# Placing the two near experts by two-part products over 256 columns, with row splits on VectorE and GpSimd and squares on ScalarE

## The chip, the cores and the metric

The kernel runs on one core of one Trainium2 chip. The metric is the time of one launch on the device in microseconds, the median of several runs. Engines: TensorE (PE in the rows; PEld are its weight loads), VectorE (DVE), ScalarE (ACT), GpSimd (POOL) and SyncE (SP, which here only issues transfers). Blocks, experts and slots are numbered from 0.

## The reference

The input is x, 625 rows of 512 float32. First a layer of graph attention over 20,000 edges, then a mixture of 8 experts, each with a residual:

```python
x = x + gnn(layernorm(x), edges, W, b_w, a, b_a)       # alpha-weighted sum of h[src] for each dst
xt = layernorm(x)                                      # (x - mean) / sqrt(var + 1e-5)
logits = xt @ Wr + br
G, idx = max(softmax(logits)), argmax(softmax(logits))
h1 = relu(xt @ W1[idx] + b1[idx])
y  = G * (h1 @ W2[idx] + b2[idx])
out = x + y
```

Each row needs only the expert it chose.

## The kernel before

The 625 rows are 5 blocks (NB) of 125 partitions (BP); row 125b+p lies in `rows[p, b, :]`, followed by five words (gate, token, mean, variance, 1/std). Stage 1 (0 to about 46 us) normalises x, projects it, and makes one-hot tiles of the edges. Stage 2 (to 75 us) counts the edges into a weight matrix and aggregates: `aggregate(b, k)` are float32 products, two records each, into one pair of PSUM banks per block.

The change is in what follows each block's aggregation. On VectorE, one queue in program order, the loop at the end of stage 2 does for each block b: `add_gnn(b)` (lines 838 to 868), then for the block before it `find_slot(b-1)` (892 to 904) and `place_near(b-1)` (885 to 889), then `choose(b)` (870 to 883).

- `add_gnn(b)`: the reciprocal of the denominator (835, 836), x2 = x + aggregate/denominator in one instruction over 512 columns (845), statistics of the row (848, 849), variance + eps (866), raw logits (867). The last block does it in two halves of 256 columns (858 to 865).
- GpSimd, `inv_std2(b)` (465 to 471): (variance + eps) to the power -0.5, then the shift -mean/std. `scatter_rows(b)` (476 to 482) sends the rows of the block by an indirect DMA to their slots in `xs_dram`. GpSimd's order is inv_std2(0), then for each b: inv_std2(b+1), scatter_rows(b).
- ScalarE, `normalise_row(b)` (619 to 623): xn = x2/std + shift, float32; `gate(b)` (625 to 629): exp of the logits with their sum.
- `choose(b)` waits for 1/std, makes the logits, their minimum, and `hot[b]`, the one-hot of the chosen expert.
- TensorE, `order(b)` (1279 to 1287): small bf16 products over `hot` that rank the rows within their expert. It waits for `hot` of the block.
- `find_slot(b)` turns the rank into a slot number, and `place_near(b)` writes `hot_near[b]`, 125 rows by 256 columns: the one-hot of the slot, where it is one of the 256 slots (2 x CAP) of experts 0 and 1, the near experts.
- TensorE, `place(b, i)` (1307 to 1317): for near expert i, 4 float32 products of 128 columns (8 records) that gather the rows of block b into `near_bank[i]`, transposed. `order(4)` stands after the fifth of the ten.

Then TensorE sums the overflow flags (1326), VectorE writes them to `flags` (925), TensorE waits for that, and experts 0 and 1 run from the placed rows: `copy_near(i)` on ScalarE (645 to 649) copies a bank to `xsT`, and `layer1(0)`, line 1352, starts. Experts 2 to 7 take their rows from `xs_dram`: SyncE loads them once all five scatters have landed (line 382), VectorE normalises them (941), TensorE transposes them (1339), with one expert's layer 1 (1352) and the layer 2 of the one before (1373 to 1375) in turn. Layer 2 multiplies in two parts: each operand is a rounded high part (type fp32r) and a rest (fp32r), so three one-record products with 512 columns take the place of float32's. `split_w2` (909) makes the rest of the weights on VectorE. Everything is ordered by hand-written waits on semaphores; within an engine the program order holds.

Of the kernel before, what the change touches and what calls it, by code (L numbers as in the profile page):

```python
# [5 lines left out]
F32 = mybir.dt.float32  # L6
# [4 lines left out]
ALU = mybir.AluOpType  # L11
# [4 lines left out]
D = 512  # L16
E = 20000
NE = 8
# [24 lines left out]
BUSY_START = 13  # L43
BEFORE_ORDER = 5
EVICT_AT = {3: (0, 1), 9: (2,), 10: (3,), 11: (4,), 12: (5,), 13: (6,)}
# [23 lines left out]
SPLIT_FROM = 0  # L69
NEAR = 2  # L70
WBUF = 4

# [9 lines left out]
def gnn_ffn(nc, x, src, dst, w_gnn, b_w, a, b_a, w_r, b_r, w1, b1, w2, b2, out):  # L82
    ctx = ExitStack()
    with ctx:
# [49 lines left out]
        b2_bc = ring_xs[:, NE * ROW:NE * (ROW + D)].rearrange("p (e n) -> p e n", e=NE)  # L134
        hot_near = ring_xs[0:BP, NE * (ROW + D):NE * (ROW + D) + NB * NEAR * CAP].rearrange("p (b n) -> p b n", b=NB)
        xs_n, xsT, h1T = (wexp_xsT[:, i * 2 * D:(i + 1) * 2 * D] for i in range(3))
# [33 lines left out]
        stats = sb("stats", [BP, 2, 6])  # L170
        mv = sb("mv", [BP, NB, 2])
        rstd1 = sb("rstd1", [BP, NB])
        vare = sb("vare", [BP, 2, NB])
# [129 lines left out]
        agg_half = sem("agg_half")  # L303
        agg_done = sem("agg_done")
        xn2_ready = sem("xn2_ready")
        hot_near_made = sem("hot_near_made")
        near_placed = [sem(f"near_placed{i}") for i in range(NEAR)]
        over_made = sem("over_made")
# [95 lines left out]
        def _(pool):  # L404
# [60 lines left out]
            def inv_std2(b):  # L465

                pool.wait_ge(var_ready, NB + b + 1)
                link(nc.gpsimd.tensor_tensor(rows[:, b, RSTD:RSTD + 1], vare[:, 1, b:b + 1], minus_half[:, :], ALU.pow))  # L468
                pool.sem_inc(rstd_ready, 1)
                nc.gpsimd.tensor_scalar(shift1[:, 1, b:b + 1], rows[:, b, MEAN:MEAN + 1], rows[:, b, RSTD:RSTD + 1],  # L470
                                        -1.0, ALU.mult, ALU.mult).then_inc(shift_ready, 1)
# [13 lines left out]
            def scatter_out(r):  # L485
                for e in range(NE):
# [5 lines left out]
                        oob_is_err=False).then_inc(out_written, 16)  # L492

            pool.wait_ge(fill_stored, 16)
            inv_std2(0)
            for b in range(NB):
                if b + 1 < NB:
                    inv_std2(b + 1)
                scatter_rows(0, b)
            scatter_out(0)  # L500
# [12 lines left out]
        def _(act):  # L513
# [116 lines left out]

            for b in range(NB):
                normalise_row(b)
                gate(b)

            def round_act(r):
# [8 lines left out]

                def copy_near(i):

                    act.wait_ge(near_placed[i], 1)
                    nc.scalar.copy(xsT[:, i, :, :],
                                   near_bank[i][:, :].rearrange("p (k n) -> p k n", k=KB)).then_inc(xsT_ready, 1)

                if static:
                    copy_near(0)
                    copy_near(1)
                else:
                    copy_xsT(0)
# [27 lines left out]
        def _(dve):  # L683
# [154 lines left out]
            def add_gnn(b):  # L838

                pair, rden = agg_pair[b % 2], den[:, b % 2, 1:2]  # L840
                if b < NB - 1:
# [3 lines left out]
                    nc.vector.scalar_tensor_tensor(halves, pair[0:BP, :, AGG0:AGG0 + HALF], rden, halves, ALU.mult,  # L845
                                                   ALU.add).then_inc(x2_ready, 1)
                    dve.wait_ge(x2_ready, b + 1)
                    link(nc.vector.bn_stats(stats[:, 0, :], rows[:, b, 0:D]))  # L848
                    link(nc.vector.bn_aggr(rows[:, b, MEAN:MEAN + 2], stats[:, 0, :]))
                else:  # L850
# [14 lines left out]
                    link(nc.vector.bn_aggr(rows[:, b, MEAN:MEAN + 2], stats[:, :, :].rearrange("p s c -> p (s c)")))  # L865
                nc.vector.tensor_scalar(vare[:, 1, b:b + 1], rows[:, b, VAR:VAR + 1], EPS, None, ALU.add).then_inc(var_ready, 1)  # L866
                nc.vector.scalar_tensor_tensor(raw[:, b, :], pair[0:BP, 0, 0:NE], rden, base_l[:, b, :], ALU.mult,
# [17 lines left out]
            def place_near(b):  # L885
# [3 lines left out]
                                        ALU.is_equal).then_inc(hot_near_made, 1)  # L889

            def find_slot(b):
# [35 lines left out]
            def round_dve(r, step):  # L927
# [97 lines left out]
        def _(pe):  # L1025
# [281 lines left out]

            def place(b, i):

                pe.wait_ge(hot_near_made, b + 1)  # L1310
                pe.wait_ge(xn2_ready, b + 1)
                for k in range(KB):
                    last = nc.tensor.matmul(near_bank[i][:, k * CAP:(k + 1) * CAP], xn[:, b, k * 128:(k + 1) * 128],  # L1313
                                            hot_near[:, b, i * CAP:(i + 1) * CAP], start=(b == 0 and k == 0),
                                            stop=(b == NB - 1), skip_group_check=True)
                if b == NB - 1:
                    last.then_inc(near_placed[i], 1)

            for b, i in [(b, i) for b in range(NB - 1) for i in range(NEAR)]:
                if (b, i) == (BEFORE_ORDER // NEAR, BEFORE_ORDER % NEAR):  # L1320
                    order(NB - 1)
                place(b, i)
            for i in range(NEAR):
                place(NB - 1, i)
            pe.wait_ge(over_made, 1)
            nc.tensor.matmul(over_sum, novr[:, :], ones_f[0:BP, 0:1], start=True, stop=True).then_inc(over_summed, 1)

            def round_pe(r):
# [99 lines left out]
```

## Time and profile before

| | before |
|---|---|
| median of 3 runs | 148.41 us (148.41 to 148.6) |
| the profiled execution | 148.38 us, its span 146.6 us |
| TensorE busy | 93% of the span, granted clock 0.994 of full |
| VectorE, ScalarE, GpSimd busy | 75%, 37%, 27% |

The span runs from the first to the last instruction; 1.8 us of the execution's own time lie around it. Times in rows are microseconds from the span's start unless they say ns. A matmul's duration is longer than the distance to the next, as they overlap. The idle time in square brackets is that of the engine just before the instruction, with what ended it.

### The profile page before, as it was taken

The page shows a single profiled execution, that of the slowest core. Times are in us where ns is not written, and L with a number is a line of the kernel's source. Part 1 is how long each engine was busy: PE and PEld are TensorE (multiplying, and loading weights), DVE is VectorE, ACT ScalarE, POOL GpSimd, SP SyncE. Part 2 cuts the span into 40 slices and gives each one's busy share as a digit, 9 for nine tenths or more (in the row PEclk, how much of TensorE's full clock was granted, in tenths as well). Part 3 has the DMA queues.
Part 4 walks back from the last instruction along what each step waited for, and adds up shares of the span by engine and source line. Part 5 has one row for each costly group of instructions (what it writes and reads, how often), then busy time and mean ns, then how long its engine had stood idle before and what let it go on. Part 6 is the DMA issues. An engine that isn't in the chain of part 4 may idle for free.

```text
span 146.6 us, 2687 instructions
## 1 busy us (share of the span) xinstructions
PE 136.8 (93%) x989; PEld 120.2 (82%) x989; DVE 110.2 (75%) x255; ACT 53.9 (37%) x112; POOL 39.4 (27%) x62
## 2 busy tenths in 40 slices
PE   7999999899998999999989989999999999999920
PEld 7899929678887988788879989999989898989710
DVE  0995999987787905799988364999999989867520
ACT  3253715622178600211222033373728182735000
POOL 7320708000004000225454400003260543522140
PEclk9999999999999999999999999999999999999997
DMA  4999999999930000931212225939798999110001
GB/s 114 260 312 364 236 315 390 386 387 382 378 115 7 0 0 4 420 152 34 61 51 75 62 79 187 337 87 384 276 378 269 401 304 389 52 63 27 4 34 53
DMA packets 14997, 28.70 MB, mean 196 GB/s; under 512 B 1991, under 2 KB 3219, under 8 KB 14852
## 3 DMA queue, kind: packets, MB, share of 16 engines
q1 hardware_dynamic: 13092, 25.80, 51.7%
q0 software_dynamic: 1760, 2.58, 5.7%
q8 instruction: 10, 0.16, 0.4%
q10 hardware_dynamic: 128, 0.10, 0.3%
q14 instruction: 7, 0.06, 0.1%
HBM read 23.78 MB, written 5.51 MB: 200 GB/s over the span
## 4 chain that ended last, share of the span: by engine, by line
PE 72%; DVE 15%; issue 4%; ACT 2%; DMA 2%; POOL 1%; DVEq 0%; POOLq 0%
PE pair L1352 20%; PE pair L1130 8%; PE pair L1178 7%; PE pair L1313 6%; PE pair L1373 5%; PE pair L1375 5%; PE pair L1374 5%; PE pair L1207 3%; PE pair L1098 2%; DVE rows L845 2%; DMA edge_i<-in_src_dram 2%; DVE stats L848 2%; PE pair L1339 2%; PE pair L1050 2%; DVE wexp_xsT L771 1%
## 5 line engine op out<-in xcount | busy, mean ns | idle before, releaser
L1352 PEld LDWEIGHTS pair<-wexp_xsT,w_sb 128*128 128x128 f32 x256 | 29.6, 192 | 1.1 <-issue 0.6
L1352 PE MATMUL pair<-wexp_xsT,w_sb 128*128 128x128 f32 x256 | 29.8, 275 | 0.5 <-DVE flags L925 0.5
L489 POOL DMA_INDIRECT out_dram<-ring_xs x8 | 15.7, 1965 | 43.2 <-DVE ring_xs L972 43.2
L751 DVE TENSOR_TENSOR ring_xs<-iota_b,key_d 125x1260 bf16<-125x1260 bf16 (+3 forms) x32 | 22.6, 759 | 1.5 <-PE pair L1178 1.2
L1207 PE MATMUL pair<-hx,wt_fill 125*125 125x265 f32 (+1 forms) x100 | 23.1, 387 | 0.0
L1207 PEld LDWEIGHTS pair<-hx,wt_fill 125*125 125x125 f32 x100 | 18.4, 188 | 2.9
L909 DVE TENSOR_TENSOR w_lo<-w_sb,w_hi 128x2048 fp32r<-128x2048 f32 x8 | 18.3, 2289 | 2.6 <-ACT w_hi L614 2.6
L1130 PE MATMUL pair<-wg,xnT 128*125 128x256 f32 (+1 forms) x80 | 19.7, 393 | 0.0
L614 ACT CAST w_hi<-w_sb 128x2048 fp32r<-128x2048 f32 x8 | 15.1, 1898 | 12.2 <-PE pair L1375 12.2
L1130 PEld LDWEIGHTS pair<-wg,xnT 128*125 128x125 f32 x80 | 14.4, 188 | 2.5 <-ACT xnT L530 0.2
L1178 PEld LDWEIGHTS pair<-ring_xs 125*126 125x126 bf16 x194 | 12.4, 138 | 1.3 <-DVE hx L784 0.6
L1373 PE MATMUL pair<-w_hi,h_hi 128*128 128x512 f32 x32 | 13.3, 417 | 0.0
L622 ACT ACTIVATE xn<-rows,shift 125x512 f32<-125x512 f32 x5 | 4.1, 813 | 25.2 <-POOL shift L470 25.2
L1178 PE MATMUL pair<-ring_xs 125*126 125x114 bf16 (+22 forms) x194 | 12.7, 221 | 0.5 <-DVE hx L784 0.5
L1375 PE MATMUL pair<-w_hi,h_lo 128*128 128x512 f32 x32 | 12.7, 397 | 0.0
L1374 PE MATMUL pair<-w_lo,h_hi 128*128 128x512 f32 x32 | 12.6, 394 | 0.0
L1313 PE MATMUL pair<-ring_xs,xn 125*128 125x128 f32 x80 | 9.4, 277 | 0.0
L1313 PEld LDWEIGHTS pair<-ring_xs,xn 125*128 125x128 f32 x80 | 9.1, 192 | 0.0
L972 DVE SCALAR_TENSOR_TENSOR ring_xs<-pair,ring_xs 128x512 f32<-128x512 f32 x8 | 6.0, 748 | 3.3 <-PE pair L1375 3.3
L761 DVE SCALAR_TENSOR_TENSOR wt_fill<-wexp_xsT,pair 125x500 f32<-125x500 f32 x7 | 4.3, 666 | 5.3 <-PE pair L1178 5.3
L468 POOL TENSOR_TENSOR rows<-vare,minus_half 125x1 f32<-125x1 f32 x5 | 2.8, 561 | 20.0 <-DVE vare L866 20.0
L435 POOL TENSOR_TENSOR rstd<-vare,minus_half 125x1 f32<-125x1 f32 x5 | 4.5, 898 | 13.2 <-DVE vare L708 13.2
(145 smaller groups left out, 194.9 us busy)
## 6 DMA issues: line engine op xcount, KB each, us to landing
w_sb<-in_L_ffn_W_dram SPq DMA_DIRECT2D x16, 1024.0 KB, 11.2
xs_dram<-wt_fill SPq DMA_DIRECT2D x1, 2068.0 KB, 13.4
ring_xs<-xs_dram SPq DMA_DIRECT2D x8, 258.5 KB, 5.0
ring_xs<-in_L_ffn_b_dram SPq DMA_DIRECT2D x1, 2048.0 KB, 6.9
rows<-in_x_dram SPq DMA_DIRECT2D x5, 224.0 KB, 7.1
wg<-in_L_gnn_W_dram SPq DMA_DIRECT2D x2, 512.0 KB, 6.1
wt_fill<-in_L_gnn_b_w_dram SPq DMA_DIRECT2D x1, 250.0 KB
rows<-in_x_dram SPq DMA_DIRECT2D x1, 130.0 KB
```

The lines of the kernel that those rows point to most:

```text
L489: pool.indirect_dma_start(out=out, out_offset=bass.IndirectOffsetOnAxis(ap=xs[:, e, TOK:TOK + 1].bitcast(U32), axis=0), in_=xs[:, e, 0:D], ...
L614: nc.scalar.copy(w2_hi[e % 2][:, :, :], w2_sb[:, e % WBUF, :, :]).then_inc(w2_hi_made, 1)
L751: ins = nc.vector.tensor_tensor(to[:, :, c0:c0 + w].rearrange("p c (w t) -> p c w t", t=2), iota_b[0:CH, i0:i0 + w].rearrange("p (w t) -> ...
L909: nc.vector.tensor_tensor(w2_lo[:, e % WBUF, :, :], w2_sb[:, e % WBUF, :, :], w2_hi[e % 2][:, :, :].bitcast(F32), ALU.subtract).then_inc(w ...
L1130: last = nc.tensor.matmul(h_bank[i % 3][0:BP, 0:at.stop - at.start], xnT[:, k, b * BP:(b + 1) * BP], wg[:, k, at], start=(k == 0), stop=(k ...
L1178: ins = nc.tensor.matmul(count_bank[g][0:SW, c0 - g * GW:c1 - g * GW], ring[0:CH, s, 0:SW], ring[0:CH, s, SW + c0 - lo:SW + c1 - lo], star ...
L1207: return nc.tensor.matmul(to, wt[:, k, b * BP:(b + 1) * BP], hx[:, k, at], start=(k == 0), stop=(k == NB - 1))
L1313: last = nc.tensor.matmul(near_bank[i][:, k * CAP:(k + 1) * CAP], xn[:, b, k * 128:(k + 1) * 128], hot_near[:, b, i * CAP:(i + 1) * CAP], ...
L1352: last = nc.tensor.matmul(to, w1_sb[:, e % WBUF, k, f * 128:(f + 1) * 128], xsT[:, e % 2, k, :], start=(k == 0), stop=(k == KB - 1))
L1373: nc.tensor.matmul(to, hi, w_hi, start=(f == 0), stop=False)
L1374: nc.tensor.matmul(to, hi, w2_lo[:, e % WBUF, f, :], start=False, stop=False)
L1375: last = nc.tensor.matmul(to, h1_lo[:, e % 2, f, :], w_hi, start=False, stop=(f == KB - 1))
```

## The change

The products of `place` serve both near experts at once, with one record each: a row block's `xn` is split into `xn_hi` (a copy to fp32r, on ScalarE) and `xn_lo` (the rest), and both multiply the 256 columns of `hot_near`. The rest is made on VectorE for blocks 0 to 2 and on GpSimd for blocks 3 and 4. For blocks 0 to 3 the statistics of x2 change: VectorE's addition gives the row sum as well, ScalarE squares the centred row with its sum, and GpSimd adds eps. The bank holds both experts' columns of two k blocks; ScalarE copies one bank and VectorE the other, and layer 1 of expert 0 waits for both. Two runs of filler products (`keep_busy`) stand before and after `order(4)`.

```diff
@@ gpsimd
             def inv_std2(b):
-                pool.wait_ge(var_ready, NB + b + 1)
+                if b < NB - 1:
+                    pool.wait_ge(squares2_ready, b + 1)
+                    link(nc.gpsimd.tensor_scalar(vare[:, 1, b:b + 1], rows[:, b, VAR:VAR + 1], 1.0 / D, EPS, ALU.mult, ALU.add))
+                else:
+                    pool.wait_ge(var_ready, NB + 1)
                 link(nc.gpsimd.tensor_tensor(rows[:, b, RSTD:RSTD + 1], vare[:, 1, b:b + 1], minus_half[:, :], ALU.pow))
...
+            def low_row(b):
+                pool.wait_ge(xn_hi_ready, b + 1)
+                nc.gpsimd.tensor_tensor(xn_lo[:, b, :], xn[:, b, :], xn_hi[:, b, :].bitcast(F32),
+                                        ALU.subtract).then_inc(xn_lo_ready, 1)
             for b in range(NB):
+                if b >= LOW_ON_DVE and b + 1 < NB:
+                    pool.wait_ge(xn_lo_ready, b)
+                    low_row(b)
                 if b + 1 < NB:
                     inv_std2(b + 1)
+                else:
+                    low_row(b)
                 scatter_rows(0, b)
@@ scalar
+            def squares_of_row(b):
+                act.wait_ge(mean2_ready, b + 1)
+                nc.scalar.activation(xn[:, b, :], rows[:, b, 0:D], ACT.Square, bias=rows[:, b, MEAN:MEAN + 1], scale=-1.0,
+                                     accum_out=rows[:, b, VAR:VAR + 1]).then_inc(squares2_ready, 1)
+            def high_row(b):
+                act.wait_ge(xn2_ready, b + 1)
+                nc.scalar.copy(xn_hi[:, b, :], xn[:, b, :]).then_inc(xn_hi_ready, 1)
             for b in range(NB):
+                if b < NB - 1:
+                    squares_of_row(b)
                 normalise_row(b)
+                high_row(b)
                 gate(b)
...
-                def copy_near(i):
-                    act.wait_ge(near_placed[i], 1)
-                    nc.scalar.copy(xsT[:, i, :, :],
-                                   near_bank[i][:, :].rearrange("p (k n) -> p k n", k=KB)).then_inc(xsT_ready, 1)
+                def copy_near():
+                    act.wait_ge(near_placed[0], 1)
+                    nc.scalar.copy(xsT[:, :, 0:2, :], near_bank[0][:, :].rearrange("p (k s n) -> p s k n", k=2, s=2)).then_inc(
+                        xsT_ready, 1)
@@ vector, add_gnn of blocks 0 to 3
                     nc.vector.scalar_tensor_tensor(halves, pair[0:BP, :, AGG0:AGG0 + HALF], rden, halves, ALU.mult,
-                                                   ALU.add).then_inc(x2_ready, 1)
+                                                   ALU.add, accum_out=sums[:, b:b + 1]).then_inc(x2_ready, 1)
                     dve.wait_ge(x2_ready, b + 1)
-                    link(nc.vector.bn_stats(stats[:, 0, :], rows[:, b, 0:D]))
-                    link(nc.vector.bn_aggr(rows[:, b, MEAN:MEAN + 2], stats[:, 0, :]))
+                    nc.vector.tensor_scalar(rows[:, b, MEAN:MEAN + 1], sums[:, b:b + 1], 1.0 / D, None,
+                                            ALU.mult).then_inc(mean2_ready, 1)
...
             def find_slot(b):
-                dve.wait_ge(gates_exp, b + 1)
-                nc.vector.reciprocal(rows[:, b, GATE:GATE + 1], gsum[:, b:b + 1])
...
+                nc.vector.scalar_tensor_tensor(slot_f[:, b:b + 1], rank[:, b:b + 1], emin[:, b:b + 1], over[:, b:b + 1],
+                                               ALU.add, ALU.add).then_inc(slot_f_ready, 1)
+                dve.wait_ge(gates_exp, b + 1)
+                nc.vector.reciprocal(rows[:, b, GATE:GATE + 1], gsum[:, b:b + 1])
                 nc.vector.scalar_tensor_tensor(slot_i[:, b:b + 1], rank[:, b:b + 1], emin[:, b:b + 1], over[:, b:b + 1],
                                                ALU.add, ALU.add).then_inc(slots_ready, 1)
-                nc.vector.scalar_tensor_tensor(slot_f[:, b:b + 1], rank[:, b:b + 1], emin[:, b:b + 1], over[:, b:b + 1],
-                                               ALU.add, ALU.add).then_inc(slot_f_ready, 1)
...
                     find_slot(b - 1)
                     place_near(b - 1)
+                if 1 <= b <= LOW_ON_DVE:
+                    low_row(b - 1)
                 choose(b)
...
                     dve.sem_inc(xs_n_ready, NEAR)
+                    dve.wait_ge(near_placed[1], 1)
+                    nc.vector.tensor_copy(xsT[:, :, 2:4, :],
+                                          near_bank[1][:, :].rearrange("p (k s n) -> p s k n", k=2, s=2)).then_inc(xsT_ready, 1)
                     split_w2(0)
@@ tensor
+            def place(b):
                 pe.wait_ge(hot_near_made, b + 1)
-                pe.wait_ge(xn2_ready, b + 1)
+                pe.wait_ge(xn_lo_ready, b + 1)
                 for k in range(KB):
+                    to = near_bank[k // 2][:, k % 2 * NEAR * CAP:(k % 2 + 1) * NEAR * CAP]
+                    nc.tensor.matmul(to, xn_hi[:, b, k * 128:(k + 1) * 128], hot_near[:, b, :], start=(b == 0 and k % 2 == 0),
+                                     stop=False, skip_group_check=True)
+                    last = nc.tensor.matmul(to, xn_lo[:, b, k * 128:(k + 1) * 128], hot_near[:, b, :], start=False,
                                             stop=(b == NB - 1), skip_group_check=True)
+                    if b == NB - 1 and k % 2 == 1:
+                        last.then_inc(near_placed[k // 2], 1)
+            for b in range(NB - 1):
+                place(b)
+            keep_busy(3, l1_bank[0][0])
+            order(NB - 1)
+            keep_busy(5, l1_bank[0][0])
+            place(NB - 1)
...
                 def layer1(e):
-                    pe.wait_ge(xsT_ready, n(e))
+                    pe.wait_ge(xsT_ready, max(n(e), NEAR) if static else n(e))
```

`low_row` on VectorE is the same subtraction as on GpSimd, with the same wait.

## Rows read from the trace of the kernel before

**Rows 1.** The page's chain that ended last, by engine.
```profile
PE 72%; DVE 15%; issue 4%; ACT 2%; DMA 2%; POOL 1%; DVEq 0%; POOLq 0%
```

**Rows 2.** The chain in order of time, 75 to 94 us: start, length, what.
```profile
75.32 0.24 DVE hot L882
...
80.57 0.37 PE pair L1286 x4
...
81.00 4.57 PE pair L1313 x40
...
86.17 7.38 PE pair L1352 x64
```

**Rows 3.** Timeline of VectorE, block 2: start, length, line, operation, tiles, count.
```profile
66.48 0.15 DVE L835 TENSOR_SCALAR den<-pair 125x1 f32<-125x1 f32 x1
...
66.87 0.75 DVE L845 SCALAR_TENSOR_TENSOR rows<-pair,den,rows 125x512 f32<-125x512 f32 x1
...
69.64 0.35 DVE L888 TENSOR_SCALAR ring_xs<-iota_g,slot_f 125x256 f32<-125x256 f32 x1
69.91 0.22 DVE L874 SCALAR_TENSOR_TENSOR lg<-raw,rows,minus_br 125x8 f32<-125x8 f32 x1
...
70.96 0.15 DVE L835 TENSOR_SCALAR den<-pair 125x1 f32<-125x1 f32 x1
```

**Rows 4.** Timelines of VectorE and GpSimd, block 0: from the variance to the choice.
```profile
59.92 0.15 DVE L866 TENSOR_SCALAR vare<-rows 125x1 f32<-125x1 f32 x1
...
60.22 0.57 POOL L468 TENSOR_TENSOR rows<-vare,minus_half 125x1 f32<-125x1 f32 x1 [12.45 <-DVE vare L866]
...
60.94 0.23 DVE L874 SCALAR_TENSOR_TENSOR lg<-raw,rows,minus_br 125x8 f32<-125x8 f32 x1 [0.73 <-POOLq L469]
```

**Rows 5.** Groups of ScalarE by shape: line, operation, tiles, count | busy us, mean ns.
```profile
L524 ACT ACTIVATE xn<-rows,mv 125x512 f32<-125x512 f32 x5 | 3.6, 725 | 0.0
...
L628 ACT ACTIVATION_READ_ACCUMULATOR gate_e<-lg,lmin 125x1 f32 x5 | 0.9, 186 | 0.0
...
L614 ACT CAST w_hi<-w_sb 128x2048 fp32r<-128x2048 f32 x8 | 15.1, 1898 | 12.2 <-PE pair L1375 12.2
```

**Rows 6.** Timelines of GpSimd and VectorE where the two run together.
```profile
14.78 1.05 POOL L435 TENSOR_TENSOR rstd<-vare,minus_half 125x1 f32<-125x1 f32 x1 [5.98 <-DVE vare L708]
...
14.62 1.43 DVE L751 TENSOR_TENSOR ring_xs<-iota_b,key_d 125x1260 bf16<-125x1260 bf16 x2
...
69.62 0.42 POOL L470 TENSOR_SCALAR shift<-rows 125x1 f32<-125x1 f32 x1 [0.21 <-DVE slot_i L901]
```

**Rows 7.** Groups of VectorE, GpSimd and TensorE by shape.
```profile
L966 DVE TENSOR_TENSOR h_lo<-wexp_xsT,h_hi 128x512 fp32r<-128x512 f32 x8 | 5.5, 693 | 0.8
...
L972 DVE SCALAR_TENSOR_TENSOR ring_xs<-pair,ring_xs 128x512 f32<-128x512 f32 x8 | 6.0, 748 | 3.3 <-PE pair L1375 3.3
...
L453 POOL TENSOR_TENSOR base_l<-hx,std 125x40 f32<-125x40 f32 x1 | 0.3, 255 | 20.2 <-DVE hx L784 20.2
...
L1207 PE MATMUL pair<-hx,wt_fill 125*125 125x256 f32 x50 | 14.2, 379 | 0.0
```

**Rows 8.** The chain in order of time, one product of layer 2.
```profile
93.55 0.23 PE pair L1373
```

**Rows 9.** Timelines, block 4: normalised rows, scatter of block 3, one-hot of slots.
```profile
79.52 0.81 ACT L622 ACTIVATE xn<-rows,shift 125x512 f32<-125x512 f32 x1 [4.03 <-POOL shift L470]
...
79.95 1.26 POOL L480 DMA_INDIRECT xs_dram<-rows,slot_i  x1 [0.47 <-issue]
...
81.93 0.35 DVE L888 TENSOR_SCALAR ring_xs<-iota_g,slot_f 125x256 f32<-125x256 f32 x1
```

**Rows 10.** Timelines, expert 2's rows: last scatter, normalising, transposes.
```profile
82.68 1.19 POOL L480 DMA_INDIRECT xs_dram<-rows,slot_i  x1 [1.47 <-DVE slot_i L901]
...
91.86 0.54 DVE L941 TENSOR_SCALAR wexp_xsT<-ring_xs 128x512 f32<-128x512 f32 x1
...
94.78 0.60 PE L1339 MATMUL pair<-ident,wexp_xsT 128*128 128x128 f32 x4
```

More of the change, by code:

```diff
@@ L43 @@
 BUSY_START = 13
-BEFORE_ORDER = 5
 EVICT_AT = {3: (0, 1), 9: (2,), 10: (3,), 11: (4,), 12: (5,), 13: (6,)}
@@ L70 @@
 NEAR = 2
+LOW_ON_DVE = 3
 WBUF = 4
@@ L134, in gnn_ffn @@
         b2_bc = ring_xs[:, NE * ROW:NE * (ROW + D)].rearrange("p (e n) -> p e n", e=NE)
-        hot_near = ring_xs[0:BP, NE * (ROW + D):NE * (ROW + D) + NB * NEAR * CAP].rearrange("p (b n) -> p b n", b=NB)
+        hot_near = over("ring_xs", NE * (ROW + D), "hot_near", [BP, NB, NEAR * CAP])
+        xn_hi = over("wexp_xsT", 0, "xn_hi", [BP, NB, D])
+        xn_lo = over("xn", 0, "xn_lo", [BP, NB, D])
         xs_n, xsT, h1T = (wexp_xsT[:, i * 2 * D:(i + 1) * 2 * D] for i in range(3))
@@ L171, in gnn_ffn @@
         mv = sb("mv", [BP, NB, 2])
+        sums = sb("sums", [BP, NB])
         rstd1 = sb("rstd1", [BP, NB])
@@ L304, in gnn_ffn @@
         agg_done = sem("agg_done")
+        mean2_ready = sem("mean2_ready")
+        squares2_ready = sem("squares2_ready")
         xn2_ready = sem("xn2_ready")
+        xn_hi_ready = sem("xn_hi_ready")
+        xn_lo_ready = sem("xn_lo_ready")
         hot_near_made = sem("hot_near_made")
-        near_placed = [sem(f"near_placed{i}") for i in range(NEAR)]
+        near_placed = [sem(f"near_placed{i}") for i in range(2)]
         over_made = sem("over_made")
@@ L643, in copy_xsT @@
                                    xsT_bank[e % 2][:, :].rearrange("p (k n) -> p k n", k=KB)).then_inc(xsT_ready, 1)
-                def copy_near(i):
-                    act.wait_ge(near_placed[i], 1)
-                    nc.scalar.copy(xsT[:, i, :, :],
-                                   near_bank[i][:, :].rearrange("p (k n) -> p k n", k=KB)).then_inc(xsT_ready, 1)
+                def copy_near():
+                    act.wait_ge(near_placed[0], 1)
+                    nc.scalar.copy(xsT[:, :, 0:2, :], near_bank[0][:, :].rearrange("p (k s n) -> p s k n", k=2, s=2)).then_inc(
+                        xsT_ready, 1)
                 if static:
-                    copy_near(0)
-                    copy_near(1)
+                    copy_near()
                 else:
@@ L865, in add_gnn @@
                     link(nc.vector.bn_aggr(rows[:, b, MEAN:MEAN + 2], stats[:, :, :].rearrange("p s c -> p (s c)")))
-                nc.vector.tensor_scalar(vare[:, 1, b:b + 1], rows[:, b, VAR:VAR + 1], EPS, None, ALU.add).then_inc(var_ready, 1)
+                    nc.vector.tensor_scalar(vare[:, 1, b:b + 1], rows[:, b, VAR:VAR + 1], EPS, None,
+                                            ALU.add).then_inc(var_ready, 1)
                 nc.vector.scalar_tensor_tensor(raw[:, b, :], pair[0:BP, 0, 0:NE], rden, base_l[:, b, :], ALU.mult,
@@ L889, in place_near, with low_row @@
                                         ALU.is_equal).then_inc(hot_near_made, 1)
+            def low_row(b):
+                dve.wait_ge(xn_hi_ready, b + 1)
+                nc.vector.tensor_tensor(xn_lo[:, b, :], xn[:, b, :], xn_hi[:, b, :].bitcast(F32),
+                                        ALU.subtract).then_inc(xn_lo_ready, 1)
             def find_slot(b):
-                dve.wait_ge(gates_exp, b + 1)
-                nc.vector.reciprocal(rows[:, b, GATE:GATE + 1], gsum[:, b:b + 1])
                 dve.wait_ge(hot_ready, b + 1)
@@ L1306, in _ @@
             order(NB - 2)
-            def place(b, i):
+            def place(b):
                 pe.wait_ge(hot_near_made, b + 1)
-                pe.wait_ge(xn2_ready, b + 1)
+                pe.wait_ge(xn_lo_ready, b + 1)
                 for k in range(KB):
-                    last = nc.tensor.matmul(near_bank[i][:, k * CAP:(k + 1) * CAP], xn[:, b, k * 128:(k + 1) * 128],
-                                            hot_near[:, b, i * CAP:(i + 1) * CAP], start=(b == 0 and k == 0),
+                    to = near_bank[k // 2][:, k % 2 * NEAR * CAP:(k % 2 + 1) * NEAR * CAP]
+                    nc.tensor.matmul(to, xn_hi[:, b, k * 128:(k + 1) * 128], hot_near[:, b, :], start=(b == 0 and k % 2 == 0),
+                                     stop=False, skip_group_check=True)
+                    last = nc.tensor.matmul(to, xn_lo[:, b, k * 128:(k + 1) * 128], hot_near[:, b, :], start=False,
                                             stop=(b == NB - 1), skip_group_check=True)
[L1316 to L1324, printed above, removed]
+                    if b == NB - 1 and k % 2 == 1:
[6 more added lines that the diff above has]
+            place(NB - 1)
             pe.wait_ge(over_made, 1)
```

## The prediction

> **What bounds the kernel now.** I read the page's chain by engine first: TensorE has 72% of it and VectorE 15% [rows 1]. The chain in order of time then says where the two change places. From layer 1 of expert 0 at 86.17 on, every piece is a TensorE product and nothing waits, so whatever moves the start of layer 1 moves the end by as much, as long as that holds. Before it, up to 75.56, the pieces are VectorE's, which writes `hot` for one block after the other; then TensorE ranks and places: order(4) begins at 80.57, right behind `hot[4]`, and from 81.00 five placements take 4.57 us, to 85.57 [rows 2]. The four others and a first run of five (76.00 to 80.57, the same 40 records and 4.57 us) were hidden behind VectorE's block 4. So three quantities set the start of layer 1: when `hot[4]` is there, what stands between it and the last placement, and what follows that.
>
> Third comes VectorE's timeline of a block: block 2 runs from 66.48 to 70.96 without a wait, a period of 4.48 us, and choose(2) itself begins 3.43 us after the block's start and takes 1.05 [rows 3]. Block 0 shows the other limit, the trip over GpSimd: VectorE's variance ends at 60.07, GpSimd starts 0.15 later, its power takes 0.57, and VectorE goes on 0.15 after that, having idled 0.73 [rows 4]. In blocks 1 to 3 this trip was covered by VectorE's own work. That cover is what the change spends.
>
> **The change part by part.**
>
> *The trip for 1/std, blocks 0 to 3.* Offsets count from the block's first VectorE instruction. The addition starts at 0.39 and takes 0.75 [rows 3], to 1.14. The two statistics instructions go (about 0.94 us of VectorE). Reading out the row sum is new on VectorE; ScalarE's read-out of such a sum takes 0.19 [rows 5], so it lies between 0 and 0.19, and I take 0.06 because it overlaps. The mean is a one-column instruction of 0.15, as the variance was [rows 4]: 1.35. ScalarE follows after about 0.04; its centring instruction has the square's form (512 columns, bias from a column, fixed scale) at 0.725 [rows 5]; with the read-out, half overlapped, the sum is there at 2.21. GpSimd starts 0.15 later, at 2.36, with the added scaling of one column (0.31, as its shift takes when nothing disturbs it) and its completion wait of 0.21 [rows 6]; then the power, 0.57, and 0.15 back: 3.60. Block 0 needs 3.14 now (57.80 to 60.94), so it loses 0.46.
>
> For blocks 1 to 3 this alone gives 3.60 + 1.05 = 4.65 instead of 4.48: +0.17 each. VectorE's own queue is not the limit: without the statistics and with the gate's reciprocal and `slot_i` behind `slot_f`, the one-hot of slots starts at 2.12 (3.16 before), and the split of the row before, 512 columns from two SBUF tensors, 0.69 by the like instruction [rows 7], runs from 2.40 to 3.09. So the split does lie in a gap. But GpSimd's two small instructions fall into just that stretch, and the trace shows what this costs: at 14.78 the power took 1.05 instead of 0.57 beside VectorE's one-hots from 14.62, and ended 0.50 after the first of those two (0.72 each); a shift that began 0.02 before a one-hot of slots took 0.42 and ended 0.05 after it [rows 6]. The same here: the scaling waits for the one-hot of slots (to 2.52), the power starts at 2.73, is held by the split and ends at 3.09 + 0.50 = 3.59; VectorE chooses at 3.74, and the period is 4.79: +0.31 a block. If the scaling too is held until the split ends, it is 3.14, then 3.35 + 0.57 + 0.15 = 4.07 and +0.64 a block. I take +0.31, with +0.17 and +0.64 as ends. `hot[4]` therefore comes 0.46 + 3 x 0.31 = 1.39 later (0.97 to 2.38).
>
> The Trainium skill (SBUF — State Buffer, on the port pair that VectorE and GpSimd share) speaks against these splits: a VectorE instruction with two SBUF inputs and a GpSimd instruction that reads SBUF exclude each other, and whichever starts second is blocked until the first has finished. By that rule the period would be the 4.79 above; the held power of the rows agrees. Its other half, VectorE blocked by GpSimd, is a rival below.
>
> *TensorE before `hot[4]`.* order(0) waits some 0.4 for `hot[0]`, order(3) about 1.4 more than now, which costs nothing by itself. Then four placements of 8 products and 3 fillers. A one-record product with 512 columns comes every 0.23 [rows 8]; with 256 I take half, 0.117 (the float32 records with 128 columns, two of four passes, come at 0.114, so weight loads don't forbid it). 4 x 0.94 + 0.69 = 4.4, from 77.4 to 81.9: just hidden behind `hot[4]` at 81.9. If the products cost more, this shows at once: twice the price is +3.8 here. The last two splits, on GpSimd, don't hold these placements unless one takes over 2 us.
>
> *From `hot[4]` to the last placement.* Three ways, all with the 1.39. (a) TensorE: order(4) from 81.96 to 82.39, five fillers of 0.23: 83.5. (b) VectorE: the one-hot of slots ends at 82.28 now [rows 9]: 83.67. (c) ScalarE and GpSimd: the normalised row ends at 80.33 + 1.39 = 81.72; 0.06 for the wait; the high part lies between a quarter of the 1.90 us of 2048 columns and the centring's 0.725 [rows 5]; I take 0.62: 82.40, and either end is covered, for GpSimd is busy with the scatter of block 3 (79.95 + 1.39, 1.26 long [rows 9]) until 82.60. Its subtraction of 512 columns is in no row. From below it is VectorE's 0.69; from above 40 columns in 0.255, scaled by columns, is 3.3 [rows 7]. The one-column read-and-write instructions of GpSimd take 0.2 to 0.3, so most of those 0.255 are fixed; nearer the lower end, I take 1.1: 83.7. The placement starts at 83.77. Seven distances of 0.117 and a last duration of 0.39 (0.379 for 256 float32 columns [rows 7]) end it at 84.98, against 85.57 now: -0.59. With 0.69 for the subtraction way (b) decides, and nothing is won; with 3.3 it costs 2.2.
>
> The Trainium skill (GPSIMD Engine Reference, Performance versus the Vector engine) has a measured 4497 ns for a float32 tensor_tensor of 2048 columns; in proportion that is an estimate of 1.12 us here, and the sum would stay as it is. No row shows it.
>
> *Behind the placement.* From 85.57 to 86.17 there are 0.60 now [rows 2]: overflow product, VectorE's cast, TensorE's start. Layer 1 waited for one ScalarE copy that ended at 85.29, hidden. Now it waits for both, and VectorE's stands behind its cast, at about 0.31 after the placement: 85.29. It reads PSUM; between 0.54 (a one-source SBUF instruction of 512 columns [rows 10]) and 0.75 (two sources, one PSUM [rows 7]) I take 0.65. With 0.1 for TensorE: 86.04. This step costs 0.46. Queued behind it is only the split of the weights, needed 7 us later. ScalarE's copy has its bank two products early and ends first.
>
> *Sum.* 1.39 later by `hot[4]`; from there 3.02 to the placement's end where now it is 5.00 to 5.08 (about -1.98); +0.46 behind it: 86.04 against 86.17, -0.13. The profiled execution's own time is 148.38 us (span 146.6 and 1.8 around it), 0.03 under the median of 148.41. 148.38 - 0.13 = 148.25; I say 148.2. A gain of 0.1% can't be told from none: below 0.2%, about 0.3 us, the measurement shows nothing.
>
> **The rivals.**
>
> *The trip is short.* The small GpSimd instructions slip between VectorE's, as a shift with 0.27 us beside a one-hot that started 0.05 later did; read-outs overlap; period at most 4.65, less if waits are shorter. `hot[4]` comes 0.97 later or sooner, and the time is 147.8, down to 147.4. For it: my offsets decide by tenths. Against: the held power, seen in three of the five early blocks (1.05, 1.06, 1.05).
>
> *The shared path costs more: slower.* Place: GpSimd's subtraction of block 4, from about 82.6. VectorE's `slot_f` (82.9), with two SBUF inputs, and the one-hot behind it come second and wait until 83.7; the one-hot then ends at 84.4 instead of 83.67, +0.65. It decides if GpSimd starts before VectorE is past `slot_f`. With it, or with the scaling held in blocks 1 to 3 (+1.0), the time is 148.8 to 149.3; I say 149.0. For it: the exclusion was seen in one direction. Against: no row shows VectorE held; its second one-hot at 15.3 was not. By the skill's rule above (SBUF — State Buffer) it goes this way.
>
> *Expert 2's rows come late.* Behind the subtraction the last scatter starts near 84.2 instead of 82.68, so the rows land up to 1.6 later than now. They are normalised at 91.86 and used at 94.78 [rows 10]: 2.9 less 0.54, so 2.4 of cover. Hidden; 0 to 0.5 if more is lost. Inside the range.
>
> *TensorE's clock falls.* It idles about 1.4 us before order(3) and 1.0 before layer 1, where it idled under 0.6; the granted clock is 0.994 over the span, so no row shows a fall. One layer 1 at half the clock is +3.6: 151.8.
>
> *The change doesn't do what it says.* A product of 256 columns still makes four passes (0.45): about +10 us; or Square needs a table load in each block: 1.28 us each, twice a block, on the trip. 156 or more. Against: the 512-column products of the same type run in one pass, Identity and Exp alternate now without a load.
>
> **How the numbers follow.** The sum as worked out, 147.95 to 148.7: 0.34 (of it 0.07 below 148.1, 0.24 within 0.3 us of now, 0.03 above). Short trip: 0.31, of it 0.02 no change. Costs more on the shared path: 0.28. Clock: 0.04. Passes or tables: 0.03. Faster 0.36, same 0.26, slower 0.38. The range takes in both ends of the trip and the usual values of the subtraction: 147.4 to 149.4; the sum's own is 147.9 to 148.7. Its 3.3 us end lies outside.
>
> **What would show it.** VectorE's period of blocks 1 to 3 at 4.79 (4.65 or less: no exclusion; 5.1: both held); a power of 0.8 to 0.9 us beside a split; GpSimd's subtraction near 1.1; placement products 0.117 apart; the copy on VectorE 0.65; layer 1 at 86.0; then no idle TensorE until the end. A start of layer 1 before 85.6 or after 86.8, or a gap after it, makes the forecast wrong.

## The result and the profile after

The changed kernel is slower, by 0.6%: 149.37 us median (149.06 to 149.69, 4 runs) against 148.42 (4 runs as well), a ratio of 1.0061 with a 95% interval of 1.0036 to 1.0086. A second series of 6 runs, `e11` below, gave 149.39 and 1.0051 (1.0031 to 1.0071). The forecast was 148.2, no change that can be told from none, with a range up to 149.4: the time lies just inside its upper edge, on the side that had been given 0.38. The profiled execution took 149.06 us with a span of 147.3, 0.68 above the one before.

The chain of the changed kernel in order of time, where the kernel before has [rows 2] (start, length, what):

```profile
76.82 0.23 DVE hot L918
...
80.47 0.36 DVE hot_near L924
...
80.88 0.39 PE pair L1361
...
82.10 0.67 PE pair L1077 x6
82.77 0.18 PE pair L1333 x4
...
83.55 0.56 DVE slot_f L941
...
84.30 0.28 DVE hot_near L924
...
84.62 0.39 PE pair L1361
...
86.14 0.70 DVE wexp_xsT L1023
86.89 7.19 PE pair L1401 x62
```

Layer 1 starts at 86.89 instead of 86.17, and beyond the 86.8 that the forecast had named as a sign of being wrong. That is the whole 0.7 us of the span: behind it TensorE again has no gap. Read upward from there, the chain passes VectorE's copy, the last placement (84.62), the one-hot of slots and `slot_f` of block 4, order(4) (L1333), the three fillers (L1077) and the placement of block 3 (80.88), and arrives at the one-hot of slots of block **3** at 80.47. `hot[4]` itself, ready at 81.88, is not in it. TensorE's timeline has the starts themselves (a piece of the chain starts only where the one before it ended):

```profile
80.88 0.39 PE L1361 MATMUL pair<-hot_near,xn_hi 125*128 125x256 f32 x1 [0.46 <-DVE hot_near L924]
...
81.94 0.83 PE L1077 MATMUL pair<-ones_f 128*128 128x128 f32 x6
82.60 0.35 PE L1333 MATMUL pair<-hot,ones_b 125*125 125x8 bf16 x4
```

VectorE's timeline of block 2, where the kernel before has [rows 3]:

```profile
67.11 0.15 DVE L870 TENSOR_SCALAR den<-pair 125x1 f32<-125x1 f32 x1
...
67.50 0.75 DVE L880 SCALAR_TENSOR_TENSOR rows<-pair,den,rows 125x512 f32<-125x512 f32 x1
68.17 0.08 DVE L880 DVE_READ_ACCUMULATOR rows<-pair,den,rows 125x1 f32 x1
...
69.21 0.35 DVE L924 TENSOR_SCALAR hot_near<-iota_g,slot_f 125x256 fp32r<-125x256 f32 x1
69.47 0.68 DVE L930 TENSOR_TENSOR xn_lo<-xn,xn_hi 125x512 fp32r<-125x512 f32 x1
71.01 0.23 DVE L910 SCALAR_TENSOR_TENSOR lg<-raw,rows,minus_br 125x8 f32<-125x8 f32 x1 [0.85 <-POOLq L480]
...
72.10 0.15 DVE L870 TENSOR_SCALAR den<-pair 125x1 f32<-125x1 f32 x1
```

The period is 4.99 us (4.48 before): the split does lie in a gap of VectorE, and VectorE still idles 0.85 behind it, waiting for GpSimd. The timelines of GpSimd and VectorE in the same kernel show why, and they show what happens at the end:

```profile
69.39 0.82 POOL L476 TENSOR_SCALAR vare<-rows 125x1 f32<-125x1 f32 x1 [0.82 <-ACT xn L644]
...
74.37 0.19 POOL L476 TENSOR_SCALAR vare<-rows 125x1 f32<-125x1 f32 x1 [1.10 <-ACT xn L644]
74.64 1.11 POOL L479 TENSOR_TENSOR rows<-vare,minus_half 125x1 f32<-125x1 f32 x1
...
82.81 1.27 POOL L508 TENSOR_TENSOR xn_lo<-xn,xn_hi 125x512 fp32r<-125x512 f32 x1
...
74.62 0.69 DVE L930 TENSOR_TENSOR xn_lo<-xn,xn_hi 125x512 fp32r<-125x512 f32 x1
...
83.36 0.15 DVE L940 TENSOR_SCALAR over<-rank 125x1 f32<-125x1 f32 x1
83.55 0.56 DVE L941 SCALAR_TENSOR_TENSOR slot_f<-rank,emin,over 125x1 f32<-125x1 f32 x1
```

The one-column scaling takes 0.82 in block 2 (0.83 in block 1) where it takes 0.19 in block 3; there the power takes 1.11 instead of 0.57. The long scaling ends just behind VectorE's split (69.47 + 0.68 = 70.15, the scaling 70.21). The long power began 0.02 after a split and ends 0.44 behind it (75.31, 75.75); by itself it takes 0.57. At the end it is the other way about: `slot_f`, one column, takes 0.56 instead of 0.22 and ends 0.03 after GpSimd's subtraction (84.08). `over`, beside the same subtraction, takes its usual 0.15; it reads one tensor in SBUF, `slot_f` two and a column besides.

The start of VectorE's block 0 differs between the profiled executions (57.79 to 58.52), for the same kernel too: 57.79 in the change, 58.30 in `e11`. It comes from far ahead: TensorE's 26 opening records take 4.84 us in the one and 5.79 in the other. So below I compare the distance from that start to the start of layer 1: 28.37 us in the kernel before (57.80 to 86.17), 29.10 in the change.

### The profile page after: what moved, and what is told of

Read it like the earlier page. It is cut to its first block, busy times and chain, and to the rows that moved or that the text cites. A ratio compares the mean times of both kernels' runs of the same rounds, so it can differ in the third digit from the quotient of the medians.

```text
span 147.3 us, 2653 instructions
## 1 busy us (share of the span) xinstructions
PE 135.1 (92%) x965; PEld 117.7 (80%) x965; DVE 109.1 (74%) x255; ACT 59.7 (41%) x124; POOL 43.3 (29%) x68
## 4 chain that ended last, share of the span: by engine, by line
PE 67%; DVE 15%; ACT 4%; issue 4%; POOL 4%; DMA 2%; DVEq 0%; POOLq 0%
PE pair L1401 20%; PE pair L1177 8%; PE pair L1225 7%; PE pair L1422 5%; PE pair L1424 5%; PE pair L1423 5%; PE pair L1254 3%; PE pair L1145 2%; ACT xn L644 2%; DMA edge_i<-in_src_dram 2%; DVE rows L880 2%; POOL rows L479 2%; PE pair L1388 2%; PE pair L1077 2%; PE pair L1097 2%
## 5 line engine op out<-in xcount | busy, mean ns | idle before, releaser
L500 POOL DMA_INDIRECT out_dram<-ring_xs x8 | 14.6, 1828 | 42.5 <-DVE ring_xs L1016 42.5
L1077 PE MATMUL pair<-ones_f 128*128 128x128 f32 x56 | 9.0, 322 | 1.0 <-POOL ones_f L420 1.0
L1077 PEld LDWEIGHTS pair<-ones_f 128*128 128x128 f32 x56 | 8.3, 233 | 1.1 <-POOL ones_f L420 1.0
L703 ACT ACTIVATE wexp_xsT<-pair,b1T 128x128 f32<-128x128 f32 x16 | 5.8, 365 | 5.4 <-PE pair L1401 5.4
```

Of the source, the lines that this page charges most:

```text
L500: pool.indirect_dma_start(out=out, out_offset=bass.IndirectOffsetOnAxis(ap=xs[:, e, TOK:TOK + 1].bitcast(U32), axis=0), in_=xs[:, e, 0:D], ...
L1077: nc.tensor.matmul(bank[:, 0:128], ones_f[:, :], ones_f[:, :], start=True, stop=True, skip_group_check=True)
```

## The experiments

The theory: **GpSimd and VectorE exclude each other** where VectorE reads two SBUF tensors or writes the wide one-hot, in both directions, and this, not the added work, is what the change pays with. Rivals: the late order(4) alone; a trip over ScalarE that is too long by itself.

**Ends of the chain: no three fillers (e1), block 4's split on VectorE (e2), both (e3).**

```diff
 e1:         for b in range(NB - 1):
                 place(b)
-            keep_busy(3, l1_bank[0][0])
             order(NB - 1)
 e2, VectorE:
                 choose(b)
+            dve.wait_ge(xn_lo_ready, NB - 1)
+            low_row(NB - 1)
             find_slot(NB - 1)
 e2, GpSimd:
                     inv_std2(b + 1)
-                else:
-                    low_row(b)
                 scatter_rows(0, b)
```

> The change without its three filler products ahead of order(4). order(4) then runs at about 81.95 instead of 82.60, directly behind the placement of block 3. Theory 'held slot': the trace of the changed kernel has slot_f at 83.55 for 0.56 us, ending 0.03 after GpSimd's subtraction (82.81 to 84.08), so VectorE is held by GpSimd; slot_f starts near 82.9 here, still behind the subtraction's start, ends at 84.1 all the same, and the time changes by less than 0.1 us. Rival 'late rank': slot_f was slow by itself and the late order(4) alone is the cause; then the one-hot of slots, and the time, come 0.65 us earlier.

> The change with the split of block 4 on VectorE, between choose(4) and find_slot(4), in VectorE's wait of 1.3 us for the ranks; GpSimd has no subtraction of block 4. Theory 'held slot': slot_f takes 0.22 instead of 0.56, the placement starts 0.34 earlier, layer 1 at about 86.55, the time 0.3 to 0.4 us less. Also the last scatter no longer stands behind the subtraction. Rival 'late rank': no change within 0.1 us, as the subtraction was hidden behind the fillers and the one-hot.

> Both edits. Theory 'held slot': the split on VectorE ends at about 83.15, where the ranks are there since 82.5; slot_f is not held; the one-hot of slots ends near 84.2 as with the split on VectorE alone, so 0.3 to 0.4 us less than the change, the fillers being covered by the split. Rival 'late rank': 0.65 us less than the change.

Measured, distance to layer 1: e1 29.09 (58.52 to 87.61), e2 28.73, e3 28.74. VectorE and GpSimd in e1:

```profile
83.54 1.27 POOL L508 TENSOR_TENSOR xn_lo<-xn,xn_hi 125x512 fp32r<-125x512 f32 x1
...
83.67 1.17 DVE L941 SCALAR_TENSOR_TENSOR slot_f<-rank,emin,over 125x1 f32<-125x1 f32 x1
```

and VectorE in e2:

```profile
82.55 0.69 DVE L928 TENSOR_TENSOR xn_lo<-xn,xn_hi 125x512 fp32r<-125x512 f32 x1 [0.67 <-ACT xn_hi L648]
83.55 0.22 DVE L939 SCALAR_TENSOR_TENSOR slot_f<-rank,emin,over 125x1 f32<-125x1 f32 x1
```

In e1 `slot_f` starts 0.61 earlier (against the block's start) and takes 1.17 instead of 0.56: it ends with GpSimd's subtraction again, and the 0.6 won ahead of it is gone. That is the test between the theory and "late rank": a start that moves and an end that stays. With the subtraction off GpSimd (e2), the same instruction takes 0.22 and layer 1 comes 0.37 earlier. Both edits together give no more: VectorE's split, which waits for the high part, now ends where the late order(4) had let VectorE go on (it takes up the ranks 25.36 us after its block 0 began in e2 and in e3). So the hold alone is worth 0.37. The late order(4) is covered twice, by the hold in e1 and by the split in e3, and no run here shows what it is worth alone.

The medians say less than the distances: e2 149.06 (ratio to before 1.0032, 1.0014 to 1.005), e3 149.59 (1.0055, 1.0033 to 1.0077), e1 150.02 (1.0111, 1.0077 to 1.0144). So e2 came out as expected (0.3 less than the change), while e1, expected within 0.1 of the change, and e3, expected 0.3 to 0.4 below it, missed in the median. Part of this goes with the clock. Without the three fillers some executions have a lower mean granted clock: e3's three at 0.976 to 0.977 took 150.04 to 150.68, its others (0.985 to 0.996) 148.35 to 149.75, and e1's two at 0.977 took 150.76 and 151.14; all of e2's twelve lie at 0.985 or above. This is taken up by e9. But e1's four others (0.995 to 0.997) took 149.79 to 150.14, also more than the change. In the profiled one of them the excess lies ahead of the edit, in the start of block 0 (58.52 against 57.79); for the rest the cause stays open.

**Ahead of `hot[4]`: the splits moved forward (e4).**

```diff
                     nc.vector.tensor_scalar(rows[:, b, MEAN:MEAN + 1], sums[:, b:b + 1], 1.0 / D, None,
                                             ALU.mult).then_inc(mean2_ready, 1)
+                    if 1 <= b <= LOW_ON_DVE:
+                        low_row(b - 1)
...
-                if 1 <= b <= LOW_ON_DVE:
-                    low_row(b - 1)
                 choose(b)
```

> The change with VectorE's splits of blocks 0 to 2 moved forward: directly behind the mean, while ScalarE squares and GpSimd has nothing to read, instead of behind the one-hot of slots. Theory 'shared path': GpSimd's scaling (0.82 in blocks 1 and 2) and power (1.11 in block 3) go back to 0.19 and 0.57; the period of blocks 1 to 3 falls from 4.93 to about 4.4 us, hot[4] comes 1.6 us earlier (80.3), and the time is 1.4 to 1.7 us less than the change, below the kernel before. Rival 'trip': the trip over ScalarE and GpSimd is long by itself and the holds only fill waiting: the period stays above 4.8 and the time within 0.3 us of the change. Rival 'TensorE': the aggregation (4.6 us a block) takes over at once, gain 0.8 us at most.

147.26 us, ratio 0.9917 (0.9888 to 0.9946): 2.1 us less than the change, by the move of one call, and more than the 1.4 to 1.7 expected. Between the profiled executions it is 1.8 (147.23 and 149.06). GpSimd and VectorE, block 2 of e4:

```profile
68.77 0.19 POOL L476 TENSOR_SCALAR vare<-rows 125x1 f32<-125x1 f32 x1 [0.82 <-ACT xn L644]
69.05 0.57 POOL L479 TENSOR_TENSOR rows<-vare,minus_half 125x1 f32<-125x1 f32 x1
...
66.50 0.15 DVE L870 TENSOR_SCALAR den<-pair 125x1 f32<-125x1 f32 x1
...
67.74 0.68 DVE L932 TENSOR_TENSOR xn_lo<-xn,xn_hi 125x512 fp32r<-125x512 f32 x1
...
69.77 0.23 DVE L912 SCALAR_TENSOR_TENSOR lg<-raw,rows,minus_br 125x8 f32<-125x8 f32 x1 [0.23 <-POOLq L480]
...
70.86 0.14 DVE L870 TENSOR_SCALAR den<-pair 125x1 f32<-125x1 f32 x1
```

The split (67.74 to 68.42) now lies under ScalarE's square, while GpSimd has nothing to do. Scaling 0.19, power 0.57; the period is 4.36 (the rivals had 4.8 and 4.6), `hot[4]` comes at 80.11, the distance is 27.30. GpSimd's scaling starts as long after the block's start as in the change (2.27, there 2.28), and the period is shorter by what the scaling is shorter, 0.63. The instructions are the same, only their meeting is gone: the 1.8 us of the distance were the exclusion.

**One part at a time: statistics as before (e7), squares alone (e8).** e7 puts `bn_stats`, `bn_aggr` and the variance back in `add_gnn`, and takes `squares_of_row` and GpSimd's scaling out. e8 keeps these and takes the placement, its order and both copies from the kernel before:

```diff
 e7:
-                                                   ALU.add, accum_out=sums[:, b:b + 1]).then_inc(x2_ready, 1)
+                                                   ALU.add).then_inc(x2_ready, 1)
                     dve.wait_ge(x2_ready, b + 1)
-                    nc.vector.tensor_scalar(rows[:, b, MEAN:MEAN + 1], sums[:, b:b + 1], 1.0 / D, None,
-                                            ALU.mult).then_inc(mean2_ready, 1)
+                    link(nc.vector.bn_stats(stats[:, 0, :], rows[:, b, 0:D]))
+                    link(nc.vector.bn_aggr(rows[:, b, MEAN:MEAN + 2], stats[:, 0, :]))
```

> The change with the statistics of x2 as before (two statistics instructions on VectorE, no squares on ScalarE, no scaling on GpSimd); splits, placement, fillers and copies as in the change. VectorE's own queue then sets the period: 4.48 less 0.10 plus 0.63 for the split, 5.0 us, against 4.93 measured in the change. Theory 'shared path': the squares gained nothing there, because what they saved on VectorE came back as held GpSimd instructions; time within 0.3 us of the change. Rival 'the squares are the loss': the trip over ScalarE costs more than it saves; then this kernel is 1 us faster than the change.

> The squares alone: statistics by ScalarE and GpSimd and slot_f ahead of the gate's reciprocal, as in the change, but the float32 placement, the order of its products and both ScalarE copies as before; no splits, no fillers. Theory 'shared path': without splits nothing holds GpSimd; the period is the trip's, about 4.3 us in blocks 1 to 3 (4.48 before) and 4.39 in block 0 (4.20 before); hot[4] 0.4 us earlier than before, time about 0.4 us less than the kernel before. Rival 'the squares are the loss': the period is 4.8 or more without any split, and the time over the kernel before by 0.6 or more.

e7: 149.42 us, ratio 1.0055 (1.0033 to 1.0077), distance 29.02, period 4.96 to 4.99. e8: 148.2 us, 0.9978 (0.9953 to 1.0002), distance 28.05, 0.32 under the kernel before, period 4.33 to 4.38. The time of e8 can't be told from the kernel before; the distance and the period can. So the trip over ScalarE is not long by itself. e8 also shows the one-hot of slots without a split behind it:

```profile
68.81 0.21 POOL L474 TENSOR_SCALAR vare<-rows 125x1 f32<-125x1 f32 x1 [0.82 <-ACT xn L631]
```

The scaling that began during the one-hot took 0.21 to 0.23 in its three blocks, where it took 0.82 with the split behind: it is the split that costs.

And in the change the squares are worth nothing, 0.08 us of the distance in the wrong direction: they shorten VectorE's block and the hold gives it back. In e7 the exclusion is there as well, but it hits the shift, off the path:

```profile
70.11 0.97 POOL L477 TENSOR_SCALAR shift<-rows 125x1 f32<-125x1 f32 x1 [0.21 <-POOL rows L475]
...
70.01 0.35 DVE L918 TENSOR_SCALAR hot_near<-iota_g,slot_f 125x256 fp32r<-125x256 f32 x1
70.27 0.68 DVE L924 TENSOR_TENSOR xn_lo<-xn,xn_hi 125x512 fp32r<-125x512 f32 x1
```

GpSimd's instruction starts behind the one-hot and is let through only behind the split that follows it (70.95), not between the two.

**Towards the best: block 4's split (e5), both copies on ScalarE (e6), order(4) first (e10).** e5 is e4 with e2's edit. e6 adds:

```diff
+                    act.wait_ge(near_placed[1], 1)
+                    nc.scalar.copy(xsT[:, :, 2:4, :], near_bank[1][:, :].rearrange("p (k s n) -> p s k n", k=2, s=2)).then_inc(
+                        xsT_ready, 1)
...
-                    dve.wait_ge(near_placed[1], 1)
-                    nc.vector.tensor_copy(xsT[:, :, 2:4, :],
-                                          near_bank[1][:, :].rearrange("p (k s n) -> p s k n", k=2, s=2)).then_inc(xsT_ready, 1)
```

> The splits of blocks 0 to 2 directly behind the mean, and the split of block 4 on VectorE between choose(4) and find_slot(4); fillers kept. Theory 'shared path': the two gains add, since one is ahead of hot[4] and one behind it. hot[4] at 80.1 as with the early splits alone, slot_f 0.22 instead of 0.57, the last placement from 82.5 instead of 82.84, layer 1 at 84.75: 0.35 us below the early splits alone, some 1.7 us below the kernel before. Rival: the split on VectorE now is itself last (GpSimd's scatter or the high part arrives late) and nothing is added.

> The same, with both banks copied by ScalarE, one after the other, none by VectorE. VectorE's copy cost 0.69 and began 0.15 behind the cast; ScalarE's second copy begins at the end of the placement and takes 0.58, so layer 1 starts 0.25 us earlier than without this edit, unless the first copy on ScalarE (its bank is done 0.46 before) still runs: then 0.1 to 0.2. Rival: layer 1 waits for the overflow flag anyway (0.30 behind the cast), gain 0.4 at most.

> The fastest so far (early splits, block 4's split on VectorE, both copies on ScalarE) with order(4) ahead of the placement of block 3, three fillers instead of five behind that, and on VectorE find_slot(4) and the one-hot of slots ahead of the split of block 4. Theory 'late rank': order(4) then starts at hot[4] instead of 0.7 behind it; the one-hot of slots comes first and the split (its input is there 0.75 after hot[4]) last; the last placement starts about 2.35 us after hot[4] instead of 2.5; gain 0.1 to 0.2 us. Rival: the split decides in both orders; nothing.

e5: 147.15 us, 0.9897 (0.9874 to 0.992), distance 26.95: the two gains add (0.35 of distance on e4; the medians, 0.1 apart, don't resolve it). e6: 146.76 us, 0.9874 (0.9851 to 0.9897), distance 26.58, 0.37 less; ScalarE's second copy overlaps the end of the first, so more than the 0.25 expected:

```profile
83.41 0.59 ACT L682 COPY wexp_xsT<-pair 128x512 f32<-128x512 f32 x1 [2.31 <-PE pair L1363]
83.89 0.59 ACT L685 COPY wexp_xsT<-pair 128x512 f32<-128x512 f32 x1
```

e10: 146.94 us, 0.9894 (0.9871 to 0.9916), distance 26.64: nothing gained, as its rival had it; `slot_f` starts 0.62 earlier than in e6, but the split, last now, ends where the one-hot ended. e6 is the fastest, some 1.9 us (1.3%) under the kernel before.

**The fillers (e9).** e5 without `keep_busy(3, ...)` and `keep_busy(5, ...)`.

> The kernel with the early splits and the split of block 4 on VectorE, without both runs of fillers (3 ahead of order(4), 5 behind). In the profiled execution nothing should change by more than 0.1 us in where layer 1 starts, since VectorE sets the last placement (26.95 us from VectorE's first instruction of block 0 to layer 1, with the fillers). Theory 'clock': TensorE idles 1.5 us more between its placements, and the mean granted clock of the executions, 0.98 to 0.996 with fillers, is at 0.98 or below in more of them; median 0.5 to 1.5 us above the kernel with the fillers. Rival: fillers do nothing here; median within 0.3 us.

149.58 us, ratio 1.0062 (1.0038 to 1.0085), against e5's 147.15: 2.4 us for eight small products that compute nothing, more than the 0.5 to 1.5 expected. Which of the two groups counts was not tried on this kernel. Here the profiled execution itself shows the fall, against what was expected of it. Busy times by stretch (stretch: length; TensorE, its weight loads, VectorE, ScalarE, GpSimd with instruction counts; granted clock, DMA share, GB/s):

```profile
80.00:82.00 2.00, 0.61 (x8) 0.46 (x6) 1.26 (x8) 0.93 (x4) 0.98 (x1) 1.00 0.15 30
82.00:84.00 2.00, 1.50 (x8) 1.43 (x8) 0.51 (x4) 0.59 (x1) 0.90 (x1) 0.73 0.31 94
84.00:86.00 2.00, 1.07 (x7) 0.81 (x6) 1.62 (x3) 0.00 (x0) 0.29 (x1) 0.50 0.29 65
...
89.00:90.00 1.00, 1.00 (x8) 1.00 (x7) 0.00 (x0) 0.91 (x4) 0.00 (x0) 0.62 0.50 85
90.00:92.00 2.00, 2.00 (x21) 2.00 (x20) 0.72 (x3) 0.23 (x1) 0.00 (x0) 1.00 0.98 315
```

TensorE had idled 1.89 us ahead of its last placement. The granted clock falls to 0.50, the lower level of 1.2 GHz, stays there through 84 to 89 and is back at 2.4 GHz by 90. In e5, with the fillers, it is 1.00 in all of these stretches. From the fifth on the placement's products come 0.21 apart instead of 0.117, and the 64 records of the two layers 1 take 9.54 us; with the fillers they took 7.41.

**The change again (e11).**

> The change itself once more, beside the two others on one chip. All theories: 0.4 to 0.8% above the kernel before; layer 1 at 29.1 us after VectorE's first instruction of block 0 (28.37 before), whatever the start of that instruction.

149.39 us, distance 29.08 (58.30 to 87.38). As expected.

## Why the prediction was wrong, point by point

- **`hot[4]`: right in sum by luck, not in its parts.** Forecast 81.9, measured 81.88. Block 0 lost 0.19, not 0.46: GpSimd's one-column scaling takes 0.19, not the shift's 0.31, and its completion wait is 0.08, not 0.21. Blocks 1 to 3 lost 0.45, 0.51 and 0.36, not 0.31 each. The mechanism was the named one, but in blocks 1 and 2 the scaling was held through the one-hot and the split, the case priced at +0.64; block 3 had the held power. Block 4 gained 0.11 by the reordering, which the forecast left out. Three misses cancelled.
- **From `hot[4]` to the last placement: here it failed.** Forecast start 83.77, measured 84.62: +0.85, the whole error in the start of layer 1. Step "TensorE before `hot[4]`" said the four placements and three fillers were over at 81.9, counting their products only. It overlooked a wait: the placement of block 3 needs the one-hot of slots of block 3, which VectorE makes within block 4, behind that block's statistics, and which ended at 80.82. The placement ran from 80.88, the fillers behind it, and order(4) started at 82.60 instead of 81.96. In the kernel before, the same placement stood *behind* order(4), so nobody waited for it. On the change's own chain the +0.85 are 0.64 for this wait, 0.34 for the held `slot_f` of the next point, and 0.13 less for the rest between order(4) and the placement.
- **The subtraction on GpSimd** took 1.27, not 1.1, and began at 82.81, not 82.62. VectorE's `slot_f`, which began second, was held until it ended. The Trainium skill (SBUF — State Buffer, SBUF: two separate sides) has this as a rule for a VectorE instruction with two SBUF inputs and a GpSimd instruction that reads SBUF: whichever of the two starts first holds the port pair that they share, and the other is blocked. The trace agrees, with 0.56 and in e1 1.17 us in place of 0.22. The forecast had this as the rival "the shared path costs more", with place and mechanism, at 0.28, for 148.8 to 149.3 us, and argued against it that no row showed VectorE held. e1 and e2 show it. It is one part of a joint cause: of the 0.85, e2 takes back 0.37, e1 nothing, e3 no more than e2. What the late order(4) is worth alone can't be separated on this path, as VectorE's split takes its place. And even with no hold the placement would have had to wait for this subtraction until 84.08, where the forecast had 83.7.
- **Behind the placement: right.** Copy 0.69 (0.65 forecast), start of layer 1 1.06 after the last product's end (84.98 to 86.04 forecast, 85.83 to 86.89 measured). The placement's own 1.21 us were forecast exactly, but from two misses that cancel: its first distance was 0.23, the others 0.117, and its last duration 0.28, not 0.39.
- **Behind layer 1: right in effect, not in size.** The last scatter started at 85.23, 2.55 later than before (the forecast: 1.5), and SyncE's loads of the rows began at 90.7, before at 88.2. VectorE waited 0.64 for expert 2's rows and normalised them at 93.33 (before 91.86); TensorE, which turned them at 95.53, did not wait. There was one table load in the whole kernel, as before, and the products' 0.117 show one pass each.
- **The clock** did not fall in the change's profile: the granted clock is 1.00 in each stretch from 80 to 92 us. The forecast had given the fillers no value; e9 shows 2.4 us, for e5, and the change itself was run without three of them (e1), never without all eight.

## What to carry to other kernels

When work is put into a gap of VectorE, look at what GpSimd does in that gap: a VectorE instruction with two SBUF operands there made a one-column GpSimd instruction of 0.19 us last 0.82, and the same instruction placed 1.1 us earlier in its block (at 1.24 instead of 2.36) was worth 1.8 us of the distance. When an order is changed, follow each wait of the moved piece to the engine that releases it and to that engine's program order; durations alone say nothing. And where two waits overlap, removing one can show nothing, as e1 did: test them singly and together.

## What the runs showed of the hardware

- The exclusion works both ways: GpSimd one-column instructions of 0.19 and 0.57 took 0.82 and 1.11 beside VectorE; VectorE's `slot_f` of 0.22, which reads two SBUF tensors, took 0.56 and 1.17 beside GpSimd's subtraction. VectorE's second addition of block 4, which reads PSUM and one SBUF tensor (and a column of reciprocals), lay inside GpSimd's subtraction of block 3 (78.16 to 79.45) and took 0.48, as in the kernel before. GpSimd instructions that came 0.08 to 0.18 us into a one-hot (the change, e7) were not let in between it and the split that followed at once, and took 0.82 to 1.00 instead of 0.19 to 0.31; one that came 0.01 after the one-hot's start took its 0.19.
- GpSimd subtracts 512 float32 columns of two SBUF tensors in 1.27 to 1.30 us, VectorE in 0.69.
- Eight small products that compute nothing, 1.8 us of them, were worth 2.4 us: with them the granted clock stayed at 1.00 (2.4 GHz), without them it fell to 0.50 (1.2 GHz) for some 6 us, after a pause of TensorE of 1.89 us.
